# Zero rows spread over six expert steps, the last expert parts behind the first maxima, and an ending of its own for the last two sequences

## The chip, the cores and the metric

The kernel runs on one core of one Trainium2 chip. The metric is the device time of one execution in microseconds (us). Before the change the median of three runs is 665.62 us (664.31 to 667.99). The engines are called as the profile calls them: PE (matrix products; PEld is its weight load), DVE (vector), ACT (scalar), POOL (GpSimd) and SP, which here only issues DMAs.

## The reference

Eight sequences of 512 tokens with 256 features pass through a layer norm (`xn`), then through two branches whose results are multiplied and added to the input:

```python
xn = layernorm(x)
# attention: 16 heads of 16 features, causal, fp32
q, k, v = split(xn @ w_qkv)
attn = softmax(causal(q k^T / 4)) @ v
s = layernorm(attn @ w_proj + b_proj + xn) * g1 + be1
# experts: each token goes to the one of 8 experts with the largest gate
e = argmax(xn @ gate_w.T);  p = softmax(...)[e];  top = p / (p + 1e-8)
y = (gelu(xn @ w1[e]) @ w2[e]) * top
g = silu(layernorm(y) * g2 + be2)
out = x + s * g
```

## The kernel before, in words

The program has four stages, one behind the other on each engine; only semaphores order the engines against each other.

**Tokens and routing.** The input is normalised, projected and routed. Each token's row gets a slot in a DRAM table sorted by expert (`sorted_x`), padded to 39 tiles of 128 rows (`MT` = 39), and is scattered there. Queries and keys are split into two half-precision parts and stored in DRAM (`split_qk`).

**Experts** (`experts`). The 39 tiles go through a pipeline of steps, written by `turns`: step p transposes tile p+1 on PE, makes its hidden layer for tile p, its output for tile p-1, on DVE the statistics of p-1, the normalising of p-2 and the gate of p-4; POOL makes the factor of p-1 (four small operations, the third a power) and scale and shift of p-2; ACT the gelu, and the tanh of p-3. SP in step p loads the rows of tile p+3 (L630), waits for the gate of p-4 and stores that tile to `sorted_g` (L646). In its step 2 SP also calls `load_unit`, and in steps 3 to 6 `load_stack(sp, 0, g)`. `load_unit` (L905 to L914) fills the rows of the attention's operands that hold a constant or nothing: one DMA of `unit` (L910) and six of `no_row` (16 partitions, 256 KB each; L913), and then SP waits until all seven have landed (L914). A stack is five DMAs (L924 to L928) that bring the query and key rows of four heads.

**Attention** (`attention`, `bodies`). For each sequence b a body of 16 steps, one head a step; the stages of a head lie in later steps (lags). PE makes the scores twice: once masked for the row maxima, which DVE takes from PSUM (L1164, `maxima`, three fills a head), and once, seven steps later, transposed, with the maxima as two more contraction rows, for ACT's exponentials (L1108). POOL zeroes what the causal mask excludes (`causal`, L1267 and L1269). PE multiplies with the values per group of four heads (L1019), ACT copies sums (L1117), PE turns them to tokens (L1044), DVE divides (`normalise`, L1186 and L1188); PE turns the result (L1052), ACT copies it (L1121), PE projects it (L1062, `project_out`), and two bodies later DVE adds the residual (L1197) and takes moments (L1203, L1207), POOL makes the factor (L1289 to L1292) and gathers the gate rows from `sorted_g` (L1285), ACT normalises (L1131), POOL applies gamma and beta (L899, L903), DVE multiplies by the gate (L1214) and adds the input (L1222), and SP stores the sequence (L968).

At the turn from experts to attention DVE's last three expert steps are interleaved with the first heads (`last_step`, called in the body of sequence 0 behind each head's maxima). Bodies 8 and 9 hold no scores any more: body 8 is the rest of sequence 7 and the finish of sequence 6, body 9 the finish of sequence 7, in which DVE applies gamma and beta.

Two places to hold on to: in body 8, step 2, `project_out` waits until DVE has divided group 0 of sequence 7 (`ot_done`), and DVE's instructions run in the order in which they are written.

## Time and profile before

| | |
|---|---|
| median of three runs | 665.62 us |
| the profiled execution | 669.07 us |
| its span, first to last instruction | 667.3 us |
| busy: PE, DVE, ACT, POOL | 602.3, 490.2, 385.0, 380.4 us |
| mean granted PE clock | 0.969 of 2.4 GHz |

The profiled execution is 1.77 us longer than its span and 3.45 us longer than the median. The page cuts the span into 40 equal slices of 16.7 us, and gives each engine's busy share in tenths:

```profile
PE   3899996879999999969999999999999999999962
DVE  5746644237788888798787887898888978988525
POOL 5440775158888888833334464655654645546572
PEclk9999999789999999969999999999999999999977
```

PE is full in most of the span. Its row dips at four places: at the start, in the seventh to ninth slice (100 to 150 us), in the eighteenth (283 to 300 us), and in the last two (634 us to the end); the granted clock falls at the same places.

### The profile page before, as it was taken

What the parts mean: (1) busy time and instruction counts of PE and PEld (TensorE: products, weight loads), DVE (VectorE), ACT (ScalarE), POOL (GpSimd) and SP (SyncE); (2) the same over time, 40 slices, a digit from 0 to 9 for tenths busy, and PEclk for the clock granted to TensorE, in tenths of its full rate; (3) what the DMA queues carried; (4) which work ended last, traced back from release to release, by engine and by line L of the source; (5) the groups of instructions that cost most, each with busy time, mean ns of one, the idle gap of its engine ahead of it and who ended that gap; (6) DMA issues with size and microseconds to landing.
All of it is one profiled execution on the core that took longest, in us unless ns stands there. A gap on an engine that the chain in (4) does not pass through costs nothing.

```text
span 667.3 us, 15503 instructions
## 1 busy us (share of the span) xinstructions
PE 602.3 (90%) x4350; PEld 381.7 (57%) x4351; DVE 490.2 (73%) x1209; ACT 385.0 (58%) x785; POOL 380.4 (57%) x699
## 2 busy tenths in 40 slices
PE   3899996879999999969999999999999999999962
PEld 2685442769888888734446555455454454555431
DVE  5746644237788888798787887898888978988525
ACT  2674333322333333329787796886977969869841
POOL 5440775158888888833334464655654645546572
PEclk9999999789999999969999999999999999999977
DMA  8899999665222222102112323233132232330212
GB/s 258 293 302 300 297 336 365 132 112 154 64 63 71 70 64 63 49 32 66 41 49 76 94 72 97 71 99 97 38 115 83 72 95 76 100 97 10 91 42 89
DMA packets 61658, 78.34 MB, mean 117 GB/s; under 512 B 8850, under 2 KB 49714, under 8 KB 61618
## 3 DMA queue, kind: packets, MB, share of 16 engines
q1 hardware_dynamic: 58354, 68.92, 34.4%
q0 software_dynamic: 3264, 8.94, 4.1%
q8 instruction: 20, 0.33, 0.2%
q14 instruction: 20, 0.16, 0.1%
HBM read 44.59 MB, written 31.36 MB: 114 GB/s over the span
## 4 chain that ended last, share of the span: by engine, by line
PE 47%; POOL 19%; issue 12%; DVE 9%; DMA 6%; ACT 3%; SPq 2%; POOLq 1%; DVEq 1%; ACTq 0%
PE psum L1019 11%; PE psum L1004 9%; PE psum L984 8%; PE psum L1062 5%; POOL sorted_x L408 5%; POOL factor L673 4%; POOL ends L683 3%; PE psum L325 3%; PE psum L985 3%; DVE mx L1164 3%; POOL factor L677 3%; DMA XN<-in_x 2%; PE psum L1044 2%; ACT region L1108 2%; PE psum L1033 2%
## 5 line engine op out<-in xcount | busy, mean ns | idle before, releaser
L1108 ACT ACTIVATE region<-psum,scales 128x512 f32<-128x512 f32 (+1 forms) x384 | 220.7, 616 | 66.5 <-PE psum L1004 63.4
L1164 DVE TENSOR_REDUCE mx<-psum 128x1 f32<-128x512 f32 (+3 forms) x512 | 223.2, 482 | 44.9 <-PE psum L985 40.2
L1267 POOL TENSOR_SCALAR_AFFINE_SELECT region<-region 128x384 f32<-128x384 f32 x128 | 68.3, 533 | 158.8 <-ACT region L1108 158.4
L984 PE MATMUL psum<-work 96*128 96x512 f16 (+3 forms) x512 | 142.9, 307 | 6.4 <-DVE mx L1164 5.9
L1004 PE MATMUL psum<-work 98*128 98x512 f16 (+3 forms) x512 | 132.3, 301 | 0.0
L1019 PE MATMUL psum<-region,v_aug 128*32 128x512 f32 (+3 forms) x1024 | 96.2, 449 | 10.7 <-issue 4.5
L985 PE MATMUL psum<-mask_b,ident_b 128*128 128x128 bf16 x512 | 100.7, 223 | 0.0
L1004 PEld LDWEIGHTS psum<-work 98*128 98x128 f16 x512 | 44.6, 97 | 67.7 <-ACT region L1108 57.5
L726 PE MATMUL psum<-region,ends 128*128 x312 | 74.5, 382 | 0.6 <-issue 0.3
L755 ACT ACTIVATE ends<-ends 128x256 f32<-128x256 f32 x39 | 16.3, 417 | 99.4 <-POOL ends L685 99.4
L984 PEld LDWEIGHTS psum<-work 96*128 96x128 f16 x512 | 50.5, 99 | 31.9 <-DVE mx L1164 13.5
L726 PEld LDWEIGHTS psum<-region,ends 128*128 128x128 f32 x312 | 56.7, 192 | 7.5 <-issue 1.4
L985 PEld LDWEIGHTS psum<-mask_b,ident_b 128*128 128x128 bf16 x512 | 51.2, 100 | 17.0
L420 PE MATMUL psum<-region,wqkv_sb 128*128 (+1 forms) x128 | 55.5, 593 | 1.0 <-DVE slot_i L517 1.0
L408 POOL DMA_INDIRECT sorted_x<-XN,slot_i x32 | 31.0, 970 | 32.3 <-DVE slot_i L517 22.8
L1019 PEld LDWEIGHTS psum<-region,v_aug 128*32 128x32 f32 x1024 | 21.0, 108 | 45.7 <-issue 38.2
L1269 POOL TENSOR_SCALAR_AFFINE_SELECT region<-region 128x128 f32<-128x128 f32 x128 | 43.0, 336 | 0.0
L420 PEld LDWEIGHTS psum<-region,wqkv_sb 128*128 128x128 f32 x128 | 24.2, 190 | 31.1 <-issue 28.9
L458 ACT ACTIVATE work<-psum,scales 128x512 f16<-128x512 f32 x32 | 22.0, 687 | 34.1 <-PE psum L420 32.8
L714 PE MATMUL psum<-ends 128*128 128x128 f32 x320 | 40.7, 282 | 0.0
L673 POOL TENSOR_SCALAR factor<-y_mv,tops 128x1 f32<-128x1 f32 x39 | 27.7, 710 | 21.1 <-DVE y_mv L782 21.1
L530 DVE SCALAR_TENSOR_TENSOR work<-psum,scales,work 128x512 f16<-128x512 f32 x32 | 23.3, 746 | 22.1 <-ACT work L458 22.1
(142 smaller groups left out, 999.4 us busy)
## 6 DMA issues: line engine op xcount, KB each, us to landing
region<-in_w SPq DMA_DIRECT2D x16, 512.0 KB, 7.5
split_qk<-work SPq DMA_DIRECT2D x32, 256.0 KB, 8.8
work<-split_qk SPq DMA_DIRECT2D x128, 64.0 KB, 2.3
sorted_x<-ends SPq DMA_DIRECT2D x10, 514.0 KB, 6.8
sorted_g<-ends SPq DMA_DIRECT2D x39, 128.0 KB, 1.7
ends<-sorted_x SPq DMA_DIRECT2D x35, 128.5 KB, 2.1
v_all<-work SPq DMA_DIRECT2D x8, 512.0 KB, 6.2
work<-split_qk SPq DMA_DIRECT2D x32, 128.0 KB, 2.4
```

The costliest lines, as they stand in the source:

```text
L408: pool.indirect_dma_start(sorted_x, bass.IndirectOffsetOnAxis(ap=slot_i[:, t:t + 1], axis=0), XN[:, t, :], None).then_inc(scattered, 16)
L420: last = t_.matmul(psum[:, BANKS[s][part], :], wqkv_sb[:, k, col:col + P], xT_kept[:, bass.ds(n, 1), k, :], start=(k == 0), stop=(k == KC ...
L673: g_.tensor_scalar(r, y_mv[:, u.s % 2, 1:2], top, top, ALU.mult, ALU.mult).then_inc(factor_steps, 1)
L726: last = t_.matmul(psum[:, Y_BANK + u.s % 2, 0:D], hidT[:, u.s % 2, c, :], w2_sb[:, bass.ds(e, 1), c, :], start=(c == 0), stop=(c == HC - 1))
L984: t_.matmul(psum[:, bank, col:col + n], q_stack[0:M_ROW, h, i * P:n], k_stack[0:M_ROW, h, 0:n], start=True, stop=False)
L985: return t_.matmul(psum[:, bank, col + n - P:col + n], ident_b[:], mask_b[:], start=False, stop=True)
L1004: last = t_.matmul(psum[:, EXP_BANK + c, col:col + T - j * P], k_stack[0:M_ROW + 2, h, j * P:(j + 1) * P], q_stack[0:M_ROW + 2, h, j * P:T ...
L1019: last = t_.matmul(psum[32 * i:32 * i + 32, O_BANK, j * P:T], v_aug[:, j, 4 * g + i, :], probs[:, 4 * (g % 2) + i, OFFSET[j]:OFFSET[j] + T ...
L1108: a.activation(probs[:, slot, c * T:c * T + n], psum[:, EXP_BANK + c, 0:n], ACT.Exp, scale=scales[:, 2:3]).then_inc(exp_done, 1)
L1164: last = v.tensor_reduce(mx[:, i, h:h + 1], psum[:, MAX_BANK + c, col:col + (i + 1) * P], axis=AX_X, op=ALU.max)
L1267: g_.affine_select(out=three, in_=three, compare_op=ALU.is_ge, fill=0.0, base=0, pattern=[[0, 3], [1, P]], channel_multiplier=-1)
L1269: g_.affine_select(out=last, in_=last, compare_op=ALU.is_ge, fill=0.0, base=0, pattern=[[1, P]], channel_multiplier=-1).then_inc(masked, 1)
```

## The change

**Zero rows.** `load_unit(sp, n)` now issues one of the six zero-row copies (n = 0 also the `unit` row) and does not wait. SP calls it once in each of the expert steps 2 to 7; PE waits for all seven before the first body. The four stacks of sequence 0 move from steps 3 to 6 to steps 36 to 39 (`STACK_STEP` = 36), the load of its values from step 7 to 40.

**Last expert parts.** DVE's step body is split into `statistics`, `normalise` and `gate`. After the last full step DVE now does only the statistics of tile 38 and the gate of tile 35; the normalising of tile 37 comes behind the first head's maxima, that of 38 behind the second's, the three gates behind the second's to fourth's. `split_maxima` stands ahead of these parts.

**The end.** Body 8 is cut to eight steps (DVE leaves it out altogether) and body 9 is gone. Each engine has a `tail` in its place. DVE finishes sequence 6 and prepares sequence 7: it needs the gate rows of sequence 7 early, so POOL gathers them into `v_next` in the last four steps of body 7 (`gather_last`), and SP loads its input into a new buffer `x_last`. With G the half gate rows, DVE makes G*be1 + x ahead of time and G*g1 as the row factor, so that behind the last moments only two operations a tile remain (`centre`, `shift`) in place of ACT's normalising, gamma, beta, gate and sum. PE projects sequence 7 in two halves, into four banks of their own. POOL makes the factor for both sequences behind all its causal masks. The last two outputs are stored in halves.

```diff
+    STACK_STEP = MT - AHEAD
...
             if known == 2:
                 env["work_emptied"](sp)
-                env["load_unit"](sp)
-            if known is not None and known - 3 in range(env["NG"]):
-                env["load_stack"](sp, 0, known - 3)
-            if known == 7:
+            if known is not None and known - 2 in range(6):
+                env["load_unit"](sp, known - 2)
+            if known is not None and known - STACK_STEP in range(env["NG"]):
+                env["load_stack"](sp, 0, known - STACK_STEP)
+            if known == STACK_STEP + env["NG"]:
...
         turns(dve, step)
-        last_steps(step, 0, 1)
+        statistics(tile(MT - 1))
+        gate(tile(MT - 4))
 
         def last_step(t):
 
-            if 1 + t < LAST:
-                last_steps(step, 1 + t, 2 + t)
+            if t == 0:
+                normalise(tile(MT - 2))
+            if t == 1:
+                normalise(tile(MT - 1))
+                gate(tile(MT - 3))
+            if t == 2:
+                gate(tile(MT - 2))
+            if t == 3:
+                gate(tile(MT - 1))
 
         return last_step
...
+        body(B - 1, **flags(B - 1))
+        if shared_end:
+            body(B, steps=8, **flags(B))
...
+        if n == 0:
+            sp.dma_start(k_stack[M_ROW:M_ROW + 2], all_heads(unit)).then_inc(unit_loaded, 16)
+        stack, row = (q_stack, k_stack)[n % 2], KROWS + 16 * (n // 2)
+        sp.dma_start(stack[row:row + 16], all_heads(no_row)).then_inc(unit_loaded, 16)
...
+            def tail():
+                sp.dma_start(x_last[:], x_tiles[B - 1]).then_inc(x_last_loaded, 16)
+                for m, buffer, steps in ((B - 2, out_sb, (N_OUT - 1, N_OUT)), (B - 1, x_last, (LAST_STEPS - 2, LAST_STEPS))):
+                    for half in range(2):
+                        pair = slice(2 * half, 2 * half + 2)
+                        sp.wait_ge(tail_steps, steps[half])
+                        sp.dma_start(out_tiles[m][:, pair], buffer[:, pair]).then_inc(last_stored, 16)
...
+            def tail():
+                def turn(k):
+                    for i in range(TT):
+                        last = t_.transpose(psum[:, TURN_BANKS_LAST[k], i * P:(i + 1) * P], attn[:, i, k * P:(k + 1) * P], ident[:])
+                    last.then_inc(at_ready, 1)
+
+                def project(k, i):
+                    return t_.matmul(psum[:, OUT_BANKS_LAST[i], 0:D], attnT[:, k, i * P:(i + 1) * P], wproj_sb[:, k, :],
+                                     start=(k == 0), stop=(k == KC - 1))
+
+                pe.wait_ge(max_free, FILLS * NH * B)
+                pe.wait_ge(ot_done, 4 * (B - 1) + 2)
+                turn(0)
+                sums_to_tokens(B - 1, 2)
+                for j in range(TT):
+                    values(B - 1, 3, j)
+                pe.wait_ge(exp_done, FILLS * NH * B)
+                pe.wait_ge(at_done, KC * (B - 1) + 1)
+                project(0, 0)
+                project(0, 1)
+                sums_to_tokens(B - 1, 3)
+                project(0, 2)
+                project(0, 3)
+                pe.wait_ge(ot_done, 4 * B)
+                turn(1)
+                pe.wait_ge(at_done, KC * B)
+                for i in range(TT):
+                    project(1, i).then_inc(op_ready, 1)
...
+            pe.wait_ge(unit_loaded, 16 * 7)
...
+            copy_attn(B - 1, 0, TURN_BANKS_LAST[0])
+            copy_sums(B - 1, 3)
+            copy_attn(B - 1, 1, TURN_BANKS_LAST[1])
...
+                def moments(m, first):
+                    for i in range(TT):
+                        dve.wait_ge(op_done, TT * m + i + 1)
+                        step(v.bn_stats(fin_stats[:, i, :], x2[:, i, :]))
+                    for i in range(TT):
+                        need(first + i + 1)
+                        step(v.bn_aggr(fin_mv[:, i, :], fin_stats[:, i, :]))
+
+                def centre(i, factor_row):
+                    step(v.scalar_tensor_tensor(out=x2[:, i, :], in0=x2[:, i, :], scalar=fin_mv[:, i, 0:1], in1=factor_row,
+                                                op0=ALU.subtract, op1=ALU.mult))
+
+                def shift(i, out, shift_row):
+                    step(v.scalar_tensor_tensor(out=out, in0=x2[:, i, :], scalar=fin_r[:, i:i + 1], in1=shift_row,
+                                                op0=ALU.mult, op1=ALU.add))
+
+                dve.wait_ge(fin_dve, D_ALL * (B - 2))
+                dve.wait_ge(out_stored, 16 * (B - 2))
+                dve.wait_ge(gathered_last, 16 * TT)
+                for half in range(2):
+                    step(v.scalar_tensor_tensor(out=half_of(out_sb, half), in0=half_of(v_next, half), scalar=0.5, in1=row(env["be1_row"]),
+                                                op0=ALU.mult, op1=ALU.mult))
+                normalise(m, 0)
+                for half in range(2):
+                    need(half + 1)
+                    step(v.scalar_tensor_tensor(out=half_of(v_next, half), in0=half_of(v_next, half), scalar=0.5, in1=row(env["g1_row"]),
+                                                op0=ALU.mult, op1=ALU.mult))
+                residual(B - 2, 0, 2, TURN_BANK)
+                dve.wait_ge(x_last_loaded, 16)
+                for half in range(2):
+                    step(v.tensor_tensor(half_of(x_last, half), half_of(x_last, half), half_of(out_sb, half), ALU.add))
+                residual(B - 2, 2, 2, TURN_BANK)
+                moments(B - 2, N_X)
+                need(N_MOMENTS)
+                for i in range(TT):
+                    centre(i, env["g1_row"])
+                normalise(m, 1)
+                dve.wait_ge(tail_factors, TAIL_FACTOR_STEPS)
+                for i in range(TT):
+                    need(N_MOMENTS + i + 1)
+                    shift(i, x2[:, i, :], env["be1_row"])
+                dve.wait_ge(gathered, 16 * TT * (B - 1))
+                for half in range(2):
+                    need(N_CENTRED + 2 * half + 2)
+                    step(v.scalar_tensor_tensor(out=half_of(gate, half), in0=half_of(gate, half), scalar=0.5, in1=half_of(x2, half),
+                                                op0=ALU.mult, op1=ALU.mult))
+                dve.wait_ge(x_loaded, 16 * (B - 1))
+                for half in range(2):
+                    need(N_SHAPED + half + 1)
+                    step(v.tensor_tensor(half_of(out_sb, half), half_of(gate, half), half_of(x_now, half), ALU.add))
+                assert count[0] == N_OUT
+                normalise(m, 2)
+                normalise(m, 3)
+                for i in range(TT):
+                    dve.wait_ge(op_ready, TT * m + i + 1)
+                    need(N_PRODUCT)
+                    v.tensor_tensor(x2[:, i, :], psum[:, OUT_BANKS_LAST[i], 0:D], XN[:, m * TT + i, 0:D], ALU.add).then_inc(op_done, 1)
+                    if i > 0:
+                        dve.wait_ge(op_done, TT * m + i)
+                        step(v.bn_stats(fin_stats[:, i - 1, :], x2[:, i - 1, :]))
+                dve.wait_ge(op_done, TT * m + TT)
+                step(v.bn_stats(fin_stats[:, TT - 1, :], x2[:, TT - 1, :]))
+                for i in range(TT):
+                    need(N_OUT + i + 1)
+                    step(v.bn_aggr(fin_mv[:, i, :], fin_stats[:, i, :]))
+                need(N_OUT + 2 * TT)
+                for i in range(TT):
+                    centre(i, v_next[:, i, :])
+                dve.wait_ge(tail_factors, 2 * TAIL_FACTOR_STEPS)
+                for i in range(TT):
+                    need(N_OUT + 2 * TT + i + 1)
+                    shift(i, x_last[:, i, :], x_last[:, i, :])
+                assert count[0] == LAST_STEPS
...
+            def gather_last(i):
+
+                if i == 0:
+                    pool.wait_ge(vaug_done, TT * B)
+                pool.indirect_dma_start(v_next[:, i, :], None, sorted_g,
+                                        bass.IndirectOffsetOnAxis(ap=slot_i[:, (B - 1) * TT + i:(B - 1) * TT + i + 1], axis=0)).then_inc(gathered_last, 16)
+
+            def factors_of(n, moments):
+                pool.wait_ge(tail_steps, moments)
+                g_.tensor_scalar(fin_r[:], fin_mv[:, :, 1], EPS, None, ALU.add).then_inc(tail_factors, 1)
+                pool.wait_ge(tail_factors, TAIL_FACTOR_STEPS * n + 1)
+                g_.tensor_tensor(fin_r[:], fin_r[:], minus_half[:], ALU.pow).then_inc(tail_factors, 1)
...
+            factors_of(0, N_MOMENTS)
+            factors_of(1, N_OUT + 2 * TT)
```

Three places show how the instructions move. **SP in the expert steps 1 to 4**, before: `sorted_x` rows are loads of tiles, `no_row` the zero rows, `split_qk` a stack.

```order
L630 DMA ends<-sorted_x 128x257 x2
L910 DMA work<-unit 2x16x512
L913 DMA work<-no_row 16x16x512 x6
L630 DMA ends<-sorted_x 128x257
L924 DMA work<-split_qk 32x4x512
```

And now:

```order
L631 DMA ends<-sorted_x 128x257 x2
L945 DMA work<-unit 2x16x512
L947 DMA work<-no_row 16x16x512
L631 DMA ends<-sorted_x 128x257
L947 DMA work<-no_row 16x16x512
L631 DMA ends<-sorted_x 128x257
L647 DMA sorted_g<-ends 128x256
L947 DMA work<-no_row 16x16x512
```

The load of tile 6 stood behind seven copies and the wait for them, and now stands behind two copies and no wait; one zero-row copy is left in each step.

**DVE at the turn from experts to attention**, from behind the last statistics to the first `split_maxima`, before: `mx` are the maxima of a head, `m_parts` the split, L789 normalises an expert tile, L794 is its gate.

```order
L789 TENSOR_SCALAR ends<-ends,y_mv,factor 128x256
L794 SCALAR_TENSOR_TENSOR ends<-ends 128x256
L1164 TENSOR_REDUCE mx<-psum 128x1 x4
L789 TENSOR_SCALAR ends<-ends,y_mv,factor 128x256
L794 SCALAR_TENSOR_TENSOR ends<-ends 128x256
L1164 TENSOR_REDUCE mx<-psum 128x1 x4
L794 SCALAR_TENSOR_TENSOR ends<-ends 128x256
L1164 TENSOR_REDUCE mx<-psum 128x1 x4
L794 SCALAR_TENSOR_TENSOR ends<-ends 128x256
L1164 TENSOR_REDUCE mx<-psum 128x1 x4
L1174 TENSOR_SCALAR m_parts<-mx 128x4x4
```

And now:

```order
L800 SCALAR_TENSOR_TENSOR ends<-ends 128x256
L1241 TENSOR_REDUCE mx<-psum 128x1 x4
L796 TENSOR_SCALAR ends<-ends,y_mv,factor 128x256
L1241 TENSOR_REDUCE mx<-psum 128x1 x4
L796 TENSOR_SCALAR ends<-ends,y_mv,factor 128x256
L800 SCALAR_TENSOR_TENSOR ends<-ends 128x256
L1241 TENSOR_REDUCE mx<-psum 128x1 x4
L800 SCALAR_TENSOR_TENSOR ends<-ends 128x256
L1241 TENSOR_REDUCE mx<-psum 128x1 x4
L1251 TENSOR_SCALAR m_parts<-mx 128x4x4
L1253 SCALAR_TENSOR_TENSOR m_parts<-mx,m_parts 128x4x4
L800 SCALAR_TENSOR_TENSOR ends<-ends 128x256
```

Each normalising stands one head later, the gate of the last tile behind the split.

**DVE behind its last maxima**, before, as far as the second residual of sequence 6: the last sum of sequence 5, the division of group 0 of sequence 7, then residual and moments of sequence 6.

```order
L1222 TENSOR_TENSOR ends<-ends 128x512
L1186 RECIPROCAL o_rec<-psum 128x16
L1188 TENSOR_TENSOR ends<-psum,o_rec 128x4x64
L1197 TENSOR_TENSOR ends<-psum,XN 128x512
L1203 BN_STATS fin_stats<-ends 128x6 x2
L1197 TENSOR_TENSOR ends<-psum,XN 128x512
```

And now:

```order
L1299 TENSOR_TENSOR ends<-ends 128x512
L1360 SCALAR_TENSOR_TENSOR ends<-v_next,rows 128x512 x2
L1263 RECIPROCAL o_rec<-psum 128x16
L1265 TENSOR_TENSOR ends<-psum,o_rec 128x4x64
L1365 SCALAR_TENSOR_TENSOR v_next<-v_next,rows 128x512 x2
L1274 TENSOR_TENSOR ends<-psum,XN 128x512
L1370 TENSOR_TENSOR x_last<-x_last,ends 128x512 x2
L1274 TENSOR_TENSOR ends<-psum,XN 128x512
```

Two products on the gathered rows, and three waits ahead of them (`fin_dve`, `out_stored`, `gathered_last`), now stand between the last sum of sequence 5 and the division of group 0.

## Rows read from the trace of the kernel before

**Rows 1.** Chain that ended last, 104 to 165 us: start us, length us, what.

```profile
132.73 9.07 DMA work<-no_row
141.82 1.98 DMA ends<-sorted_x
```

**Rows 2.** Timeline of POOL, first of four factor operations: start us, us, engine line.

```profile
141.36 0.58 POOL L673 TENSOR_SCALAR factor<-y_mv,tops 128x1 f32<-128x1 f32 x1 [0.34 <-DVE y_mv L782]
150.43 0.58 POOL L673 TENSOR_SCALAR factor<-y_mv,tops 128x1 f32<-128x1 f32 x1 [5.17 <-DVE y_mv L782]
...
275.55 0.77 POOL L673 TENSOR_SCALAR factor<-y_mv,tops 128x1 f32<-128x1 f32 x1
```

**Rows 3.** Busy time in the stretch of the zero rows: engines, clock, DMA share, GB/s.

```profile
125.00:140.00 15.00, 14.59 (x100) 13.26 (x98) 5.79 (x15) 4.58 (x14) 6.58 (x16) 1.00 0.89 99
```

**Rows 4.** Timeline of PE and DVE in expert steps 4 and 5.

```profile
136.43 0.38 PE L705 MATMUL psum<-ident,ends 128*128 128x128 f32 x2
141.80 0.42 DVE L794 SCALAR_TENSOR_TENSOR ends<-ends 128x256 f32<-128x256 f32 x1
```

**Rows 5.** Page, DMA issues: form, count, KB each, median us to landing.

```profile
work<-split_qk SPq DMA_DIRECT2D x128, 64.0 KB, 2.3
sorted_x<-XN,slot_i POOLq DMA_INDIRECT x32, 7.0
```

**Rows 6.** Timeline of DVE and PE at the turn to attention, 274 to 295 us.

```profile
274.56 0.41 DVE L794 SCALAR_TENSOR_TENSOR ends<-ends 128x256 f32<-128x256 f32 x1
282.21 0.38 PE L984 MATMUL psum<-work 96*128 96x512 f16 x1
284.18 0.79 DVE L789 TENSOR_SCALAR ends<-ends,y_mv,factor 128x256 f32<-128x256 f32 x1 [0.93 <-POOL factor L679]
285.23 1.67 DVE L1164 TENSOR_REDUCE mx<-psum 128x1 f32<-128x512 f32 x4
287.48 0.79 DVE L789 TENSOR_SCALAR ends<-ends,y_mv,factor 128x256 f32<-128x256 f32 x1 [0.58 <-POOL factor L679]
294.50 0.18 DVE L1174 TENSOR_SCALAR m_parts<-mx 128x16 f16<-128x16 f32 x1
```

**Rows 7.** Timeline of SP, first and last DMA of one stack, body of sequence 0.

```profile
306.08 0.36 SPq L924 DMA_DIRECT2D work<-split_qk  x1
308.34 0.58 SPq L928 DMA_DIRECT2D work<-split_qk  x1
```

**Rows 8.** Timeline of all engines from the last maxima to the end, 622 to 667 us.

```profile
622.41 0.41 SPq L968 DMA_DIRECT2D out_dram<-ends  x1
624.73 0.42 DVE L1188 TENSOR_TENSOR ends<-psum,o_rec 128x256 f32<-128x256 f32 x1
625.46 1.95 PE L1062 MATMUL psum<-wproj_sb,ends 128*128 128x256 f32 x8
631.81 4.83 ACT L1108 ACTIVATE region<-psum,scales 128x512 f32<-128x512 f32 x9 [0.84 <-PE psum L1004]
637.81 0.52 POOL L1267 TENSOR_SCALAR_AFFINE_SELECT region<-region 128x384 f32<-128x384 f32 x1
638.64 2.45 PE L1019 MATMUL psum<-region,v_aug 128*32 128x512 f32 x16 [2.98 <-POOL region L1269]
645.49 0.66 PE L1052 MATMUL psum<-ident,ends 128*128 128x128 f32 x4 [0.81 <-DVE ends L1188]
645.95 1.29 DVE L1222 TENSOR_TENSOR ends<-ends 128x512 f32<-128x512 f32 x2
648.05 0.60 ACT L1121 ACTIVATE ends<-psum 128x512 f32<-128x512 f32 x1 [1.27 <-PE psum L1052]
656.20 1.05 POOL L1290 TENSOR_TENSOR fin_r<-fin_r,minus_half 128x4 f32<-128x4 f32 x1
660.71 0.76 DVE L903 TENSOR_TENSOR ends<-ends,rows 128x256 f32<-128x256 f32 x2
663.90 0.38 SPq L968 DMA_DIRECT2D out_dram<-ends  x1
```

133 lines of the change are left out of this document (80 added, 53 removed).

## The prediction

> **What bounds the kernel now.** I read the page first, then the chain, then timelines. The page's slices (shown with the profile) say that PE is full for most of the span, and dips at the expert start, at the turn to attention and at the end. These are the three places the change touches, so I leave the rest of the span as it is, and work out each place against the profiled execution.
>
> At the expert start the chain runs through the zero-row copies: the last one is waited for during 9.07 us, and only behind it comes the load of a tile's rows, landing in 1.98 [rows 1]. The reader is to see in POOL's timeline what that costs: the first factor operation of tile 3 begins at 141.36, that of tile 4 at 150.43, with 5.17 us of idleness [rows 2]. From then on the 32 tiles 4 to 35 follow at (275.55 - 150.43)/31 = 4.04 us [rows 2]: POOL sets this pace.
>
> At the turn DVE is the bound. It is through with the last statistics at 284.18 - 0.93 = 283.25, and then waits twice for POOL's factors, 0.93 and 0.58 us, although PE had started the first head's scores at 282.21 [rows 6].
>
> At the end the work is a chain: ACT's last nine exponentials run without a gap to 636.64, the last mask begins only at 637.81, since POOL makes the factors of sequence 6 ahead of it, and PE takes up the last group at 638.64 [rows 8]. From the last exponential to the end of the span pass 667.3 - 636.64 = 30.7 us in which hardly two engines work side by side.
>
> **The change part by part. Zero rows.** What goes is SP's wait and six copies ahead of tile 6's rows. The step from tile 3 to tile 4 should fall from 9.07 to the pace of the others: 9.07 - 4.04 = 5.0 us gained [rows 2]. POOL's pace stays: nothing is added on it, and the stacks that leave SP's steps 3 to 6 were not what POOL waited for.
>
> What is late next? In step 4 SP stands at the gate of tile 0, which ends at 142.22 [rows 4]. Then come the store, one zero-row copy and the load of tile 8's rows: three issues, about 0.4 to 0.6 us each [rows 7], so about 143.6. The copy moves 256 KB, at 99 GB/s [rows 3] in 2.6 us; the load itself takes 1.98 [rows 1]. If the load has to stand behind the copy it lands at 148.2, if not at 145.6. It is due at 148.5: tile 5's transposes began 4.93 us ahead of tile 3's factor (136.43 against 141.36), and tile 6's factor is then due at 141.36 + 3 x 4.04 = 153.5 [rows 2, 4]. So the copies should just hide, and steps 5 to 7 repeat the same spacing. Cost taken: none. The other end: if a copy alone needs the 9.07 us of the last of the six [rows 1], tile 8 is there at 154.7, 6.1 us late, and this part loses 1.1 instead of gaining 5.0. I stay at 5.0, since the 9.07 was spent behind a backlog and the stretch of it gives the rate [rows 3].
>
> The trace shows six copies draining at an even rate and a load issued into the emptied queue [rows 1, 3]; no load was issued into a full one. The Trainium skill, page "DMA: Bandwidth & Descriptors", section "Queues, rings and completion order", says that each DMA engine takes the descriptors of a ring in order. By it the later of the two landings holds, with 0.3 us to spare, and the sum is the same; it speaks for the first rival below, and without it I would give that rival half its chance.
>
> **The turn.** The four stacks now start behind the gate of tile 32, which ends at 274.97 [rows 6]; with the store about 275.4. Five DMAs take 308.34 + 0.58 - 306.08 = 2.84 us of SP [rows 7], and landing 2.3 [rows 5]: about 280.4, ahead of PE's first scores at 282.21 [rows 6]. Each later stack follows a gate later, some 3.5 us, and is needed only after four heads, 4 x 1.67 us [rows 6]. Hidden, with 1.8 us of cover for the first.
>
> On DVE the same instructions are done, less the waits. The first head's maxima begin behind the gate of tile 35, at about 283.6. The normalising of tile 37 then comes at about 285.3, later than the 284.18 of before, when its factor has long been there; that of tile 38 at about 287.6, when its factor is there too (DVE got it at 287.48 before). POOL reaches the scale of tile 37 behind the factor of 38, so the later normalising keeps nobody waiting. Gain: 0.93 + 0.58 = 1.5 us; the gate that moves behind the split is paid in either order. From below 0, if PE, at its lower clock here, feeds the heads no faster; from above 2.5, if the gates also meet less of POOL's work. I take 1.5, the two rows.
>
> **The end.** DVE's tail starts with waits: sequence 5's output must be stored and sequence 7's gate rows gathered. The store is issued at 622.41; the last store of all is issued at 663.90 and the span ends 3.4 later [rows 8], so it has landed at about 625.6. I let the gathers be there by then too. Two 512-wide products follow, 1.29 as the pair of sums [rows 8], then the division of group 0, done at 627.6; before it was done at 625.15 [rows 8]. Behind it PE stands in its second step of body 8, with the scores of a good four heads still to make, and behind PE ACT. So everything up to the last exponential moves by about 2.4: from 636.64 to 639.0. This is a price that the change adds.
>
> From there in the new order: mask 0.83 [rows 8], 639.9; POOL's factors, the power 1.05 [rows 8] and 0.4 for the small one and the waits, 641.3; four 256-wide shifts at 0.38 (0.76 a pair) and four 512-wide operations at 0.65 [rows 8], 645.4; two divisions at 0.7, 646.8. The last group's values and sums are done beside this. Then PE's turn 0.66, ACT's copy 0.60 [rows 8], the first projection with gaps 0.8: 648.9. Four residuals and four statistics at the 0.42 of a 256-wide operation on PSUM [rows 8]: 652.3. Moments 0.4, factors 1.45, the centring beside them: 654.1. Four shifts: 655.6. The last half store, 3.4 at most: 659.0. The gain is 667.3 - 659.0 = 8.3.
>
> Bounds: gathered rows may come later; the only indirect DMAs with a landing on the page take 7.0 [rows 5], and from an issue at about 622 that is 629.0 instead of 625.6, so 3.4 less: 4.9. Without any hold of PE 2.4 more: 10.7. I take 8.3, nearest to the store's row.
>
> The pair of sums ran while POOL stood still [rows 8]. The Trainium skill, page "SBUF — State Buffer", section "SBUF: two separate sides", says that a DVE operation with two SBUF inputs and a GpSimd operation that reads SBUF lock each other out for a whole instruction. The new products meet masks of 0.52 [rows 8]; one mask ahead of each product would make the hold 1.0 longer and the time 651.8, which my range has anyway.
>
> **Sum.** 5.0 + 1.5 + 8.3 = 14.8. The profiled execution of 669.07 would become 654.3, its span 652.5, and the median of 665.62, which is 3.45 below that execution, becomes 650.8.
>
> **The rivals.**
> - *The zero rows still hold the tiles.* The load of tile 8 stands behind a copy and is late, up to 6.1 us. For it: only 0.3 us to spare. Against it: the rate of the copies [rows 3]. Time up to 656.9; a spill of one copy (2.6) gives 653.4.
> - *The gathers hold DVE's tail.* They stand in POOL between masks, and PE waits with them. For it: the 7.0 us of the scatters [rows 5]. Against it: that was with 32 in a row. 650.8 + 3.4 = 654.2.
> - *The division is not late at all*, because the store lands sooner: 650.8 - 2.4 = 648.4. Against it: the store's own row.
> - *The turn gains nothing*, so this part doesn't do what it says: 652.3. PE's lower clock speaks for it, DVE's waits against.
> - *Slower: SP becomes the bound at the turn.* The stacks now stand in its last steps. If each of a stack's DMAs, which like the zero rows touch few partitions, needed 2.6 us of SP or queue, a stack would take 13 us, and the fourth would land at 275.4 + 52 + 2.3 = 329.7. Head 12 is due at about 283.6 + 12 x 1.67 = 303.6, so 26.1 us late, 11.3 more than all gains: 677. It decides from (303.6 + 14.8 - 275.4 - 2.3)/4 = 10.2 us a stack. It took 2.84 [rows 7].
>
> **How the numbers follow.** The sum as worked out, within 648.5 to 653: 0.55. No late division 0.08; turn without gain 0.09; gathers 0.12; zero rows 0.13, alone or with the gathers; SP at the turn 0.03. The range 647.0 to 656.5 reaches past the earliest case and to most of the zero-row case; left out are its far end, both holds at once, and SP. About 0.5% or 3.3 us is what a measurement of this kernel tells from no change. All cases but the last lie more than 3.3 below 665.62, so faster 0.94; 0.03 each for the same and slower.
>
> **What would show it.** POOL's first factor operations of tiles 3 and 4 about 4 us apart, and PE with no wait for tile 8's rows in steps 5 to 8. DVE's first maxima directly behind one gate, and no wait for a factor at the turn. PE waiting some 2 us in front of the first projection of body 8, and DVE's first product ending near the store's landing. The end 20 us behind the last exponential, not 30.7. It would be wrong if PE waited for rows or for a stack at the turn, or if the hold in body 8 went past 5 us.

## The result, and the profile after

The changed kernel takes 661.85 us (median of 15 runs, 657.19 to 663.06), the kernel before 665.62 (15 runs, 664.27 to 670.68). The ratio is 0.9922, with a 95% interval of 0.9902 to 0.9943: a gain of 3.8 to 6.5 us (5.2 by the ratio itself), where 14.8 had been forecast, with 656.5 as the far end of the range. The change is faster, as forecast, by about a third of what was forecast.

The page after, its first lines and the slices that stand above for the kernel before:

```profile
span 660.1 us, 15494 instructions
...
PE   3899998699999999989999999999999999999873
...
PEclk9899999699999999959999999999999999999996
```

The dip of the seventh to ninth slice is smaller, that at the turn (eighteenth) too. The last three slices stand at 8, 7 and 3 instead of 9, 6 and 2: PE has a new hole in the first of them (610 to 627 us) and is idle for less in the other two. The granted clock dips in the second slice too, which it did not in the trace of before.

The profiled execution (661.86) lies on its median, that of before (669.07) 3.45 above its own. So stretches are compared below over all traces of the study, each measured inside its own trace. "With" and "without" say whether a kernel holds that part of the change as it was made.

| stretch, from row to row | without, us | with, us | mean difference | forecast |
|---|---|---|---|---|
| experts: PE's first transposes to POOL's first factor operation of tile 38 | 164.1 to 164.5 (3 traces), 166.5 to 166.7 (3) | 161.3 to 162.3 (9) | -3.6 | -5.0 |
| turn and attention: that operation to the first exponential of sequence 7 | 312.5 to 312.8 (7) | 310.8 to 311.9 (13) | -1.3 | -1.5 |
| first to last exponential of sequence 7 | 37.6 (7) | 42.4 to 43.8 (8) | +5.2 | +2.4 |
| last exponential to the span's end | 28.5 to 32.3 (7) | 21.9 to 23.9 (7) | -7.0 | -10.7 |

All stretches run from the start of an instruction, in the last row to the span's end. In the third row lies the time for which PE is held up in body 8, called the hold below. The sum is -6.7, a little past the interval of the timing; the spans of the three traces of before and the two of the changed kernel differ by 5.7 on average, inside it. The lines that answer to the rows of before follow.

Timeline of POOL, the first factor operation of tiles 3 and 4 (start, length): 3.90 apart, where [rows 2] has 9.07. This step went as forecast.

```profile
142.22 0.57 POOL L675 TENSOR_SCALAR factor<-y_mv,tops 128x1 f32<-128x1 f32 x1 [0.29 <-DVE y_mv L792]
146.12 0.67 POOL L675 TENSOR_SCALAR factor<-y_mv,tops 128x1 f32<-128x1 f32 x1
```

Timeline of DVE at the turn: the first maxima follow one gate, 0.31 after its start, and the normalising of tile 37 waits for nothing, where [rows 6] has 0.93.

```profile
279.49 0.39 DVE L800 SCALAR_TENSOR_TENSOR ends<-ends 128x256 f32<-128x256 f32 x1
279.80 1.68 DVE L1241 TENSOR_REDUCE mx<-psum 128x1 f32<-128x512 f32 x4
281.39 0.82 DVE L796 TENSOR_SCALAR ends<-ends,y_mv,factor 128x256 f32<-128x256 f32 x1
```

Timeline of DVE and PE in body 8, to be held against the row of 625.46 in [rows 8]: DVE waits 4.14 for the gathers of sequence 7's gate rows, makes two products and then the division; PE waits 2.72 for it, and then needs 3.45 for eight projections that took 1.95.

```profile
621.93 1.29 DVE L1360 SCALAR_TENSOR_TENSOR ends<-v_next,rows 128x512 f32<-128x512 f32 x2 [4.14 <-DMA v_next<-sorted_g,slot_i]
623.43 0.42 DVE L1265 TENSOR_TENSOR ends<-psum,o_rec 128x256 f32<-128x256 f32 x1
624.00 3.45 PE L1105 MATMUL psum<-wproj_sb,ends 128*128 128x256 f32 x8 [2.72 <-DVE ends L1265]
```

Busy time of that stretch (PE, PEld, DVE, ACT, POOL, granted clock, DMA share, GB/s): the clock is 0.73 on average, behind the wait.

```profile
625.00:630.00 5.00, 5.00 (x25) 3.34 (x25) 2.27 (x4) 2.00 (x4) 1.71 (x2) 0.73 0.12 44
```

Timeline of the end: shifts, the division of group 2 behind them (its first half, 643.01), PE's sums of group 3, last turn, last eight projections, last store.

```profile
639.01 1.68 DVE L1353 SCALAR_TENSOR_TENSOR ends<-ends,fin_r,rows 128x256 f32<-128x256 f32 x4 [3.59 <-POOL fin_r L1450]
...
643.01 0.25 DVE L1263 RECIPROCAL o_rec<-psum 128x16 f32<-128x16 f32 x1
643.82 0.63 PE L1087 MATMUL psum<-ident,o_sb 128*128 128x128 f32 x4 [2.58 <-issue]
...
645.49 1.06 PE L1138 MATMUL psum<-ident,ends 128*128 128x128 f32 x4
...
647.24 3.78 PE L1142 MATMUL psum<-wproj_sb,ends 128*128 128x256 f32 x8 [0.69 <-ACT ends L1195]
...
655.17 1.17 SPq L1012 DMA_DIRECT2D out_dram<-x_last  x2
```

PE stands idle for 2.58 ahead of the sums of group 3. The profile names no releaser ("issue"); by the code the sums wait until DVE has divided group 2 (`ot_done`), and that stands behind POOL's factors, four shifts, two products and two adds. The last eight projections take 3.78, at the lower clock again.

### The profile page after: what moved, and what is told of

It reads as the page before. It is cut to its first block, busy times and chain, and to the rows that moved or that the text cites. A ratio compares the mean times of both kernels' runs of the same rounds, so it can differ in the third digit from the quotient of the medians.

```text
span 660.1 us, 15494 instructions
## 1 busy us (share of the span) xinstructions
PE 602.8 (91%) x4350; PEld 383.2 (58%) x4351; DVE 492.2 (75%) x1219; ACT 381.0 (58%) x777; POOL 374.6 (57%) x686
## 4 chain that ended last, share of the span: by engine, by line
PE 51%; POOL 17%; issue 12%; DVE 9%; DMA 5%; ACT 3%; POOLq 1%; DVEq 1%; SPq 1%; ACTq 0%
PE psum L1062 10%; PE psum L1047 9%; PE psum L1027 9%; POOL sorted_x L408 5%; PE psum L1105 4%; PE psum L325 3%; POOL factor L675 3%; PE psum L1028 3%; POOL ends L685 3%; DVE mx L1241 3%; PE psum L716 3%; PE psum L728 3%; POOL factor L679 2%; ACT region L1182 2%; DMA XN<-in_x 2%
## 5 line engine op out<-in xcount | busy, mean ns | idle before, releaser
L1027 PEld LDWEIGHTS psum<-work 96*128 96x128 f16 x512 | 50.7, 99 | 28.8 <-DVE mx L1241 10.7
L408 POOL DMA_INDIRECT sorted_x<-XN,slot_i x32 | 31.1, 972 | 33.8 <-DVE slot_i L517 24.4
L420 PEld LDWEIGHTS psum<-region,wqkv_sb 128*128 128x128 f32 x128 | 24.2, 190 | 31.1 <-issue 28.9
L789 DVE BATCH_NORM_STATS2 y_stats<-psum 128x6 f32<-128x256 f32 x39 | 16.8, 432 | 31.2 <-PE psum L728 31.2
```

What stands on the lines that cost most here:

```text
L408: pool.indirect_dma_start(sorted_x, bass.IndirectOffsetOnAxis(ap=slot_i[:, t:t + 1], axis=0), XN[:, t, :], None).then_inc(scattered, 16)
L420: last = t_.matmul(psum[:, BANKS[s][part], :], wqkv_sb[:, k, col:col + P], xT_kept[:, bass.ds(n, 1), k, :], start=(k == 0), stop=(k == KC ...
L1027: t_.matmul(psum[:, bank, col:col + n], q_stack[0:M_ROW, h, i * P:n], k_stack[0:M_ROW, h, 0:n], start=True, stop=False)
```

## The experiments

Ratios are to the kernel before, measured beside each; the interval is of 95%. Lines of a kernel are in its own numbering.

### Each part alone

**zero_rows**: the kernel before with the SP part only (`load_unit`, `STACK_STEP`, PE's wait).

> Only the SP part of the change on the kernel before: zero rows over six steps, stacks in the last four, wait for them on PE. Theory 1 (the two traces side by side): POOL's factor of tile 4 comes about 4.3 us earlier, PE's slower steps 5 to 8 give 0.6 to 1.2 of it back, so 3.7 us faster, ratio about 0.9945. Theory 2 (the prediction's term): 5.0 us faster, 0.9925. Theory 3: the 9.07 us wait of the profiled execution of before was an unusually long one, since that execution lay 3.45 us above its median; then no more than 1 to 2 us are gained, 0.998.

Measured: 664.8 us, ratio 0.9974 (0.9955 to 0.9992), 1.7 us faster (0.5 to 3.0). Experts 161.7. Theory 3 is nearest. The timing goes better with the three traces without the part that differ by 2.5 in the table's first row than with the mean of -3.6.

**last_parts**: the kernel before with DVE's order at the turn only.

> Only DVE's last expert parts behind the first maxima, on the kernel before. Theory 1: the two waits for factors at the turn, 0.93 and 0.58 us, go and stay gone: 1.5 us faster, ratio 0.9977. Theory 2: the head start is given back in the first sequence, where PE at its lower clock or ACT sets the pace: within 0.5 us, ratio 1.000, with the first maxima 1.5 us earlier but the last of sequence 0 not earlier.

Measured: 666.07 us, 1.0007 (0.9985 to 1.0029). The first maxima come 1.6 us earlier behind the last factor. The last maxima of sequence 0 come 0.7 earlier (30.9 us behind that factor instead of 31.6 to 31.8), and so does the first exponential of sequence 7 (311.9 instead of 312.5 to 312.8). So about half is given back in sequence 0 and the rest is kept, between the two theories. The time shows no gain, and its interval allows 1.0 at most. In all 13 traces with this part that exponential comes earlier than in any of the 7 without, by 1.3 on average.

**end_only**: the kernel before with the new end only.

> Only the separate program for the end, on the kernel before. Theory 1 (the two traces side by side): the division of group 0 stands behind the gathers and two products and holds PE by some 3 us, and the first projections run 1.5 us longer at PE's lower granted clock behind this hold, so 4.7 us lost ahead of the last exponential; behind it 7.2 us gained; net 2.5 us faster, ratio 0.9962. Theory 2 (the prediction): 2.4 lost, 10.7 gained, 8.3 us faster, 0.9875. Theory 3: the median gains nothing, since the profiled execution of before was a long one: ratio 1.000.

Measured: 664.23 us, 0.9973 (0.9951 to 0.9994), 1.8 us faster. First to last exponential of sequence 7 takes 42.5 instead of 37.6, and the end stands 21.9 behind it instead of 28.5 to 32.3. Theory 1.

The three timings add up to about 3 us, less than the 5.2 of the whole change; with 1.2 to 1.5 us of uncertainty on each, the difference is not clear of noise.

### What holds the end

**division_first**: the changed kernel, one line moved.

```diff
+                normalise(m, 0)
                 dve.wait_ge(fin_dve, D_ALL * (B - 2))
                 dve.wait_ge(out_stored, 16 * (B - 2))
                 dve.wait_ge(gathered_last, 16 * TT)
...
-                normalise(m, 0)
```

> The changed kernel with one step moved: DVE's division of group 0 of the last sequence stands ahead of the tail's three waits and the first two products. Theory 1 (the division behind the gathers is what holds PE): division at about 0.1 us behind PE's sums instead of 3.1, PE's first projection of body 8 without a wait, at the full clock, the second held about 1.2 us by the products ahead of the first residual; the last exponential and the end some 3.3 us earlier than in the changed kernel, ratio to before about 0.987. Theory 2 (PE's lower clock comes anyway, as DVE and the projections are then merely waited for elsewhere): within 1 us of the changed kernel, 0.991 to 0.993.

Measured: 658.93 us, 0.9891 (0.9869 to 0.9914). The timeline of PE, both projections of sequence 6: the first follows DVE without a wait, at the full clock; the second waits 1.50 for the first residual, which stands behind two pairs of products.

```profile
622.25 1.95 PE L1105 MATMUL psum<-wproj_sb,ends 128*128 128x256 f32 x8
626.70 1.97 PE L1105 MATMUL psum<-wproj_sb,ends 128*128 128x256 f32 x8 [1.50 <-DVE ends L1274]
```

First to last exponential takes 39.7 instead of 42.4. So the division behind the gathers was the larger half of the hold, as theory 1 has it; the products ahead of the residual are the other.

**sums_early**: the changed kernel with the divisions of groups 2 and 3 moved.

```diff
+                normalise(m, 2)
                 dve.wait_ge(tail_factors, TAIL_FACTOR_STEPS)
...
+                normalise(m, 3)
                 dve.wait_ge(x_loaded, 16 * (B - 1))
...
-                normalise(m, 2)
-                normalise(m, 3)
```

> The changed kernel with only the divisions of groups 2 and 3 moved: group 2 ahead of the wait for POOL's factors, group 3 behind the gate products. Theory 1: the last exponential stays where it was (about 20 us of expert and attention differences aside), the end 3.3 us closer behind it: 20.7 us instead of 24.0; 658.6, ratio about 0.988. Theory 2 (the shifts and products of sequence 6 bound the end, whatever stands between): within 1 us of the changed kernel, 0.991 to 0.993.

Measured: 657.2 us, 0.9836 (0.9801 to 0.9871). The end stands 19.2 behind the last exponential instead of 23.9: theory 1, and more than it said, since PE's last projections now run at the full clock. Timeline of PE, the sums of group 3, without a wait, and the last eight projections:

```profile
641.51 0.60 PE L1087 MATMUL psum<-ident,o_sb 128*128 128x128 f32 x4
...
644.34 1.99 PE L1142 MATMUL psum<-wproj_sb,ends 128*128 128x256 f32 x8 [0.69 <-ACT ends L1195]
```

**products_late**: both moves, the first residual ahead of the three waits, and the gamma products and the adds of x behind the division of group 1. The two beta products stay behind the waits.

```diff
+                normalise(m, 0)
+                residual(B - 2, 0, 2, TURN_BANK)
                 dve.wait_ge(fin_dve, D_ALL * (B - 2))
...
-                normalise(m, 0)
+                residual(B - 2, 2, 2, TURN_BANK)
+                moments(B - 2, 2)
...
+                normalise(m, 1)
                 for half in range(2):
...
+                normalise(m, 2)
                 dve.wait_ge(tail_factors, TAIL_FACTOR_STEPS)
...
+                normalise(m, 3)
                 dve.wait_ge(x_loaded, 16 * (B - 1))
```

> The changed kernel with DVE's tail in another order: the division of group 0 and the first residual ahead of the waits, two products ahead of the second residual, the other two and the adds of x behind the division of group 1, the division of group 2 ahead of the wait for POOL's factors, that of group 3 behind the two gate products. Theory 1 (DVE's order is what holds PE, in body 8 and at the end): against the division moved alone, PE's second projection loses its wait of 1.5 us, and the last turn of PE comes 3.3 us earlier, since the sums of group 3 no longer wait for the division of group 2; 658.9 - 1.5 - 3.3 = 654.1, ratio to before about 0.982. Theory 2 (the end is bound by the last group's values, copy and projections at PE's lower clock): at most 1.5 us faster than the division moved alone, 0.987 or above.

Measured: 654.86 us, 0.9797 (0.9768 to 0.9826). First to last exponential 38.0, against 37.6 in the kernel before: no more than 0.4 of the hold is left. Theory 1.

### What the zero-row copies cost

**memset_rows**: no copies; DVE and POOL clear the stacks.

```diff
+        for n in (2 * half, 2 * half + 1):
+            ops.memset(work[:, n * quarter:(n + 1) * quarter], 0.0).then_inc(zeroed, 1)
...
-        sp.dma_start(stack[row:row + 16], all_heads(no_row)).then_inc(unit_loaded, 16)
```

> The changed kernel without any zero-row copy: DVE and POOL, both idle while the first tile's rows land, clear the two stacks with two memsets each (about 1.8 us apiece by DVE's memset of 128x1028 in 0.92 us). Theory 1 (the copies, wherever they stand, slow PE's tiles: a step beside a copy takes 4.33 us, without one 3.73): all of PE's steps fall to 3.73, POOL alone sets the pace of 3.9 to 4.04, and the factor of tile 8 comes 41.5 us behind PE's first transposes instead of 43.3; 1.8 us faster than the changed kernel, ratio to before about 0.9895. Theory 2 (the 0.3 us gaps belong to the steps' own code): steps 5 to 8 stay at 4.33, within 0.5 us of the changed kernel, 0.992. Theory 3: the memsets don't fit ahead of the first weight copy and cost up to 3 us, 0.996.

Measured: 663.72 us, 0.9934 (0.9904 to 0.9963), so no gain. Its timeline tells why. First PE's products in the changed kernel beside a copy (a gap of 0.34, the whole step 4.3), then the same products here:

```profile
147.32 1.99 PE L728 MATMUL psum<-region,ends 128*128 x8 [0.34 <-issue]
```

```profile
146.51 1.89 PE L736 MATMUL psum<-region,ends 128*128 x8
```

From tile 3 to tile 12 all steps take 3.73 and no gap is left: theory 1 on the copies. But DVE's memsets stood ahead of its first copy of weights, and PE's third transposes came 8.5 us behind the first ones instead of 5.2: theory 3 too.

**second_tiles**: other steps for the copies.

```diff
-            if known is not None and known - 2 in range(6):
-                env["load_unit"](sp, known - 2)
+            if known in ZERO_STEPS:
+                env["load_unit"](sp, ZERO_STEPS.index(known))
```

`ZERO_STEPS` is (2, 3, 5, 7, 9, 11); one more turn of the ring is written out, so that steps 9 and 11 exist by number.

> The changed kernel with the zero-row copies in steps 2, 3, 5, 7, 9 and 11 instead of 2 to 7 (one more turn of the ring written out for it). Theory 1: PE's steps of about 4.3 us are those that run beside a copy; they now alternate with steps of 3.73 and lie among tiles 6 to 13. Theory 2: they belong to the code that is written out: tiles 5 to 12 all take 4.3 us, whether a copy runs or not.

One execution: 661.56 us. The experts take 160.3 instead of 161.9. SP's last two copies, then PE's transposes: the steps beside these copies take 4.35 and 4.59, those between 3.74 and 3.78. That speaks for theory 1 and against theory 2, by which all would take 4.3. But it holds for these two copies only: beside those issued at 149.9 and 157.7 us the steps take 3.86 and 4.00, without a gap. So not every copy costs a step.

```profile
165.20 0.60 SPq L948 DMA_DIRECT2D work<-no_row  x1
173.23 0.59 SPq L948 DMA_DIRECT2D work<-no_row  x1
166.34 0.38 PE L708 MATMUL psum<-ident,ends 128*128 128x128 f32 x2
170.69 0.38 PE L708 MATMUL psum<-ident,ends 128*128 128x128 f32 x2
174.43 0.38 PE L708 MATMUL psum<-ident,ends 128*128 128x128 f32 x2
179.02 0.43 PE L708 MATMUL psum<-ident,ends 128*128 128x128 f32 x2
182.80 0.38 PE L708 MATMUL psum<-ident,ends 128*128 128x128 f32 x2
```

**best**: products_late, and the four memsets on POOL alone.

```diff
         for n in range(RING):
             load_rows(pool, Pos(0, n), rows_first)
+        zero_work(pool, nc.gpsimd)
```

> The kernel with DVE's tail in the later order (products_late), and in place of the zero-row copies four memsets on POOL alone, which stands idle from 118 to 131 us. Theory 1 (copies slow PE's steps; in memset_rows only DVE's memsets ahead of the first weight copy ate the gain): no gap in PE's steps 5 to 8, the first two tiles where they were in the changed kernel, the factor of tile 8 some 41.5 us behind PE's first transposes, 1.7 us faster than products_late: 653.2, ratio about 0.977. Theory 2 (something else pays, such as POOL's first factors behind its memsets): within 0.5 us of products_late, 0.980.

Measured: 652.22 us, 0.9755 (0.9723 to 0.9786), and a second time 651.71, 0.9762 (0.9728 to 0.9796). It beats the kernel before by over 2%, and the changed kernel by about 1.7% if the two ratios to before are compared. Experts 160.0 and 160.5, no gap in PE's steps. Theory 1.

### What belongs to the single execution

**a_and_c, b_and_c, a_and_b** (A the SP part, B the turn, C the end), one execution each.

> The SP part and the end program, without DVE's new order at the turn. Asked here: in the six traces that hold all three parts PE's granted clock falls to the lower level at 26.6 to 28.3 us for some 3 to 5 us and the experts start at 120.1 to 122.5, in the four that hold none or one it stays at full and they start at 118.9 to 119.3. Theory 1 (the whole program is what shifts the start): this one has the fall only if this pair is enough. Theory 2 (chance of the single execution): it can fall either way, and no rule over the pairs is to be seen. By the sums of the traces about 2.5 + 3.6 = 6.1 us less than before, if there is no fall.

> DVE's new order at the turn and the end program, with the six zero-row copies in a row as in the kernel before. Theory 1: a fall of the clock at 26 to 31 us only if this pair is enough for it; theory 2: chance. The first four tiles run beside the copies, so PE's steps there show gaps and take 4.3 us and the factor of tile 8 comes 45.3 to 45.9 us behind the first transposes, as in last_parts and end_only; by the sums about 1.7 + 3.6 = 5.3 us less than before, if there is no fall.

> The SP part and DVE's new order at the turn, without the end program. Theory 1: a fall of the clock at 26 to 31 us only if this pair is enough for it; theory 2: chance. No hold in body 8: last exponential 37.6 us behind the first of the last sequence as in the kernel before, end 31 us behind it; by the sums about 2.5 + 1.7 = 4.2 us less than before, if there is no fall.

Measured: 664.51, 666.68 and 662.17 us. All three show the fall of the clock at 27 us, which up to then looked as if it belonged to the complete change. Further executions of kernels already run were to decide:

> The kernel before, unchanged, a second look. If the clock's fall at 26 to 31 us belongs to the program, it is not here and the experts start at 118.9 to 119.4; if it is chance, it may be here, at about 121. From tile 3's factor to tile 4's: 9 us with PE's clock at the lower level behind the wait for rows, or 5.6 without.

> The changed kernel, unchanged, a second look. If the fall of the clock belongs to the program it is here again, experts at 120 to 122.5; if it is chance, it may be missing. Steps 5 to 8 of PE 4.3 us, the hold in body 8 some 5 us, as in the first trace.

Measured: before_2 665.75, before_3 (a third execution, expected alike) 666.73, after_2 661.03, zero_rows_2 (the SP part alone, a second execution) 664.83 us. Busy time from 26 to 31 us in before, before_2, after and after_2 (the clock is the third number from the end):

```profile
26.00:31.00 5.00, 3.68 (x23) 3.12 (x22) 4.89 (x21) 3.68 (x8) 2.77 (x4) 1.00 1.04 333
26.00:31.00 5.00, 3.68 (x15) 3.15 (x14) 4.89 (x21) 2.96 (x7) 2.76 (x5) 0.66 1.03 323
26.00:31.00 5.00, 3.81 (x15) 3.41 (x16) 4.89 (x22) 2.96 (x7) 2.76 (x5) 0.66 0.96 313
26.00:31.00 5.00, 3.68 (x23) 3.13 (x22) 4.89 (x21) 3.68 (x8) 2.77 (x5) 1.00 1.02 333
```

Both kernels appear with and without the fall, and so does the SP part alone (1.00 in zero_rows, 0.56 in zero_rows_2). So it belongs to no part of the change, and the theory of a shifted start falls; what decides it in one execution stays open. Two stretches on which the forecast leaned vary as well. POOL's factors of tiles 3 and 4 in before_2 lie 5.59 apart, not 9.07:

```profile
144.63 0.57 POOL L673 TENSOR_SCALAR factor<-y_mv,tops 128x1 f32<-128x1 f32 x1 [0.92 <-DVE y_mv L782]
150.22 0.57 POOL L673 TENSOR_SCALAR factor<-y_mv,tops 128x1 f32<-128x1 f32 x1 [1.70 <-DVE y_mv L782]
```

And PE's last sixteen projections, in before and in before_2 (start, length):

```profile
648.70 5.89 PE L1062 MATMUL psum<-wproj_sb,ends 128*128 128x256 f32 x16 [0.69 <-ACT ends L1121]
```

```profile
647.54 3.72 PE L1062 MATMUL psum<-wproj_sb,ends 128*128 128x256 f32 x16 [0.69 <-ACT ends L1121]
```

Of six traces with the old copies three have 8.7 to 9.1 between the two tiles and three 5.6. Busy time from 143 to 148 us in before and before_2 shows the difference, clock 0.66 against 1.00:

```profile
143.00:148.00 5.00, 4.16 (x21) 4.01 (x22) 0.00 (x0) 1.07 (x4) 2.10 (x4) 0.66 0.60 180
143.00:148.00 5.00, 3.37 (x25) 2.86 (x25) 2.55 (x8) 1.35 (x4) 3.76 (x7) 1.00 0.41 118
```

PE had waited 3.48 for the rows in before and 1.63 in before_2, where its steps beside the copies had been slower. All six traces with the old copies are of these two kinds: a wait of 3.15 to 3.48 and the lower clock behind it in three, a wait of 1.63 to 1.67 and the full clock in three. From the first transposes to the factor of tile 4 pass 31.1 us in before, 29.4 in before_2 and 26.0 in the changed kernel. So of the 5.1 us that this stretch lost in the profiled pair 3.4 belong to the copies and the wait, and 1.7 to the clock behind it, which half of the executions don't pay.

### Four operations moved in the best kernel

In products_late and best the end stands 21.6 behind the last exponential, against 19.2 in sums_early: the last masks and the last group's values have become longer.

**best_2**: the adds of x behind the division of group 2, the gamma products ahead of that of group 3.

```diff
-                    step(v.scalar_tensor_tensor(out=half_of(v_next, half), in0=half_of(v_next, half), scalar=0.5, in1=row(env["g1_row"]),
...
+                normalise(m, 2)
                 dve.wait_ge(x_last_loaded, 16)
...
-                normalise(m, 2)
...
+                    step(v.scalar_tensor_tensor(out=half_of(v_next, half), in0=half_of(v_next, half), scalar=0.5, in1=row(env["g1_row"]),
```

> The best kernel with four DVE operations moved: the two adds of x to behind the division of group 2, the two products of the last sequence's gate ahead of the division of group 3, both where no mask runs. Theory 1 (DVE's operations with two tensors in SBUF and POOL's masks hold each other up): the last masks are back at 0.52 and 0.29, the last group's values start 0.7 to 1.0 us earlier against the last exponential and mostly at the full clock, 2.4 us instead of 4.0; the division of group 3 is not later than the sums; 1.0 to 2.5 us faster than the best kernel, ratio about 0.973. Theory 2 (masks of that length are POOL's own, after a gather): masks stay at 1.06 and 0.74, within 0.5 us of the best kernel, 0.9755.

Measured: 652.44 us, 0.9781 (0.9749 to 0.9813): no gain. POOL's last masks and PE's last group of values in best, then in best_2:

```profile
632.19 1.06 POOL L1438 TENSOR_SCALAR_AFFINE_SELECT region<-region 128x384 f32<-128x384 f32 x1 [0.47 <-ACT region L1187]
633.21 0.74 POOL L1440 TENSOR_SCALAR_AFFINE_SELECT region<-region 128x128 f32<-128x128 f32 x1
634.00 4.03 PE L1067 MATMUL psum<-region,v_aug 128*32 128x512 f32 x32 [0.68 <-POOL region L1440]
```

```profile
629.66 0.52 POOL L1438 TENSOR_SCALAR_AFFINE_SELECT region<-region 128x384 f32<-128x384 f32 x1 [0.92 <-ACT region L1187]
630.13 0.29 POOL L1440 TENSOR_SCALAR_AFFINE_SELECT region<-region 128x128 f32<-128x128 f32 x1
630.72 2.36 PE L1067 MATMUL psum<-region,v_aug 128*32 128x512 f32 x32
...
637.41 0.69 PE L1143 MATMUL psum<-ident,ends 128*128 128x128 f32 x4 [1.97 <-DVE ends L1270]
638.79 3.78 PE L1147 MATMUL psum<-wproj_sb,ends 128*128 128x256 f32 x8 [0.69 <-ACT ends L1200]
```

The masks are back at 0.52 and 0.29 and the values at 2.36, as theory 1 says. But the products now hold the division of group 3, PE waits 1.97 for it (row of 637.41), and its last eight projections take 3.78 at the lower clock, not the 1.99 of best. The gain was given back one wait later.

## Why the prediction was wrong

**Zero rows, 5.0.** Right in mechanism: the wait is gone, tiles 3 and 4 lie 3.90 apart, no tile of rows came late, so the first rival did not occur. The load of tile 8 does stand behind its copy: issued at 144.16, it landed at 148.66, where the working has 148.2, and PE took the tile up at 149.14. The view of the DMA issues from 140 to 150 us has the median of the two loads there, 4.4 us from issue to landing, where [rows 1] has 1.98:

```profile
ends<-sorted_x SPq DMA_DIRECT2D x2, 128.5 KB, 4.4
```

Wrong in size: -3.6 on average, -2.5 or -4.7 by what the execution of before does. Two things were missed. The row of 9.07 held a loss that half of the executions don't have, the lower clock behind the longer wait. And "POOL's pace stays" fails in four steps: beside a copy PE's step takes 4.3, over POOL's 4.04. Without copies (best, both timings) the experts are 1.4 to 1.9 us shorter.

**The turn, 1.5.** The two waits went, the first maxima are 1.6 earlier, and by the traces 1.3 of it on average is left at the first exponential of sequence 7. The term held; only the timing of the part alone, too coarse for it, doesn't show it.

**The end, 8.3: the term that failed.** Two parts of it.
The hold was named, with its place, but as 2.4. By the traces it is 5.2 on average, and 4.7 in the profiled execution. PE's sums of group 0 and its second projection, in before and then in the changed kernel:

```profile
623.77 0.63 PE L1044 MATMUL psum<-ident,o_sb 128*128 128x128 f32 x4
628.38 1.97 PE L1062 MATMUL psum<-wproj_sb,ends 128*128 128x256 f32 x8
```

```profile
619.43 0.63 PE L1087 MATMUL psum<-ident,o_sb 128*128 128x128 f32 x4 [0.19 <-ACT m_rows L1187]
628.43 1.96 PE L1105 MATMUL psum<-wproj_sb,ends 128*128 128x256 f32 x8
```

From the sums to the end of the division pass 4.42 instead of 1.38, that is 3.0 (the gathers landed at 621.81, some 0.8 later than the forecast has the store, as the second rival says, at a quarter of its price). Then 4.43 instead of 2.92 pass between the two projections of PE, 1.5 more, for the clock fell behind PE's wait: in all eight traces with this wait, and in none of the five without it (division_first, products_late, best, its second timing, best_2). The working had no term for what a wait does to the work behind it. The two make 4.5 of the 4.7.

Behind the last exponential 10.7 were forecast and 7.0 came. The last nine exponentials of the changed kernel:

```profile
631.86 4.83 ACT L1182 ACTIVATE region<-psum,scales 128x512 f32<-128x512 f32 x9 [0.84 <-PE psum L1047]
```

From the end of the last exponential the forecast has 20.0 us, the trace 660.1 - 636.7 = 23.4. The step that failed is "the last group's values and sums are done beside this": the sums of group 3 can't be, as they wait for the division of group 2, and PE's wait of 2.58 is followed by the lower clock. In parts: the divisions 0.7 later, turn, copy and projections 1.2 longer (lower clock), the last store 0.8 longer, 0.7 in small steps. And the 30.7 that it was to replace was itself 28.1 in four of seven traces without the new end: sixteen projections took 5.89 at the lower clock in the profiled execution and 3.72 in others.

**The common fault** is the step "the median becomes 650.8". The sum was made against an execution 3.45 us above the median, and then taken off the median. The rows do not show which of them hold an excess; two did, the clock behind the rows' wait and that of the last projections, and both are in the change's reach. An excess in a row that goes is no gain of the median. Rival by rival: slower at the turn did not occur (SP's stacks cost nothing that any trace shows), nor did a turn without gain; the gathers did hold DVE; "no late division" was made true only by moving it, and gave 2 to 3 us (0.9891 against 0.9922, 658.93 against 661.85).

The Trainium skill, page "SBUF — State Buffer", section "SBUF: two separate sides", was cited ahead for DVE's operations with two inputs in SBUF beside POOL's masks. The masks of best and best_2 agree with it in kind: 0.52 became 1.06, 0.29 became 0.74. In the changed kernel it did not lengthen the hold: the first two products took the forecast 1.29, and only the adds of x, behind the first projection, met masks (a pair took 1.61 instead of 1.28).

## What to carry to other kernels

Read a saving from two or three executions, not from one: rows that hold an engine's slower clock behind a wait come and go, and the profile that lay above its median here had two such rows. Price a wait on PE with what follows it, not only with its length. In a new order on one engine, put first what another engine waits for, and work for later behind it; here that was worth some 7 to 8 us (661.85 to 654.86, ratio 0.9922 to 0.9797), more than the change itself.

## What was not expected of the hardware

- DMA copies into 16 partitions of SBUF lengthen PE's steps from 3.73 to some 4.3 us, by a gap of 0.2 to 0.6 and a next group of products of 1.99 instead of 1.89, though PE waits for none of their data. That these gaps come with copies is shown (they stand only in steps beside one, and memset_rows and best have none), though not beside every copy (second_tiles); through what is open. By the code PE loads its expert's number just there.
- The same kernel shows PE's clock falling from 2.4 to 1.2 GHz in one execution and not in the next: at 27 us in one of three executions of before, each time behind a wait of 1.32; at 143 in two of three, behind waits of 3.15 and 3.48 and not behind one of 1.63. The Trainium skill, page "TensorE: Matmul & The Clock Gate", section "What's actually happening", says of the start of a kernel that the point of change varies from run to run. Here, in mid-kernel, even whether the clock falls at 27 us varies. A fall cost 1.5 to 2.2 us here (3.45 against 1.95 for eight projections, 5.89 against 3.72 for sixteen).
